# Explicit waits for the subject weights, register reads moved on DVE and PE, and a ScalarE copy moved ahead of a conversion

## The chip, the cores and the metric

The kernel runs on one core of one Trainium2 chip. The metric is device time of one execution in microseconds (us). Engines are named PE (TensorE), DVE (VectorE), ACT (ScalarE), POOL (GpSimd) and SP (SyncE, which here only issues DMAs).

## The reference

A batch of 128 samples, each a 128 x 512 fp32 matrix x. Each sample passes four residual layers, and each layer picks its parameters by an id of that sample:

```python
def reference(x, subject, delta_t, category, language, ...):
    x = x + (einsum('bnh,boh->bno', x, W0[subject]) + b0[subject])      # 8 subjects, 512 x 512
    x = x + rotate_pairs(x, amplitude ** delta_t, frequency * delta_t)  # mixes neighbouring rows
    x = x + (einsum('bsd,bdh->bsh', x, W2[category]) + b2[category])    # 64 categories, 512 x 512
    h = relu(x @ W1[language] + b1[language])                           # 9 languages, 512 -> 128
    y = x + h @ Wup[language] + bup[language]                           # 128 -> 512
    return x + (layernorm(y) * gamma[language] + beta[language])
```

## The kernel before

**Order of samples.** The kernel first sorts the 128 samples by subject, so that the 1 MB matrix of a subject (W0) is fetched and converted once for each of the 8 subjects that occur. The ids stand in an SBUF table `ids`. An engine that needs one reads it into a register (`value_load`): `language_of` (L202), `is_first` (L205: whether this sample is the first of its subject), `ordinal_of` (L208: the how-manieth subject it is). In the profile such a read is three sequencer instructions: TENSOR_LOAD, FUSED_REGOPS and SEQ_ASSERT.

**One step per sample.** Every engine has its own program, an unrolled loop over the 128 places s of the sorted order, and the engines meet at semaphores. SP's program is the exception: it is a loop in hardware of 12 steps a turn. Within a step:

- PE, in this order: `l0_front(s+1)` (first part of the subject product of the next sample, L740 and L744), `l2(s)` (the category product, L779, L783, L789), `l0_back(s+1)` (L751, L757), `transpose_x3(s)` (L799), `up(s-1)` (L818), `rotate(s+1)` (L768), `down(s)` (L809).
- The 512-wide products run on fp32r operands split in a high and a low part. ACT makes the high part of each weight (`round_w2` L486, `convert_w0` L462 and L463), DVE the low part by a subtraction (`rest_of_w2` L629, `split_w0` L610). W2 is new in each step, W0 only in 8 of the 128.
- DVE, in this order: `rest_of_x2T(s)` (L644), `rest_of_w2` twice (L629), `make_mix(s+1)` (L604), `centre(s-2)` (L668), `finish_l2(s)` (L651), `finish_norm(s-2)` (L679), `finish_l0(s+1)` (L637), `statistics(s-1)` (L657, L659, L661), and then `rest_of_w0(s+2)` under an `If`.
- ACT, in this order: `relu_hT(s-1)` (L500), `round_x(s+2)` (L458), `make_diag(s+2)` (L451), `round_w2(s+1)` (L486), `round_w0(s+2)` under an `If`, `copy_x3T(s)` (L507), `round_x2T(s+1)` (L493).
- POOL adds the identity to each arriving weight (`fold_w2` L375, `fold_w0` L369), makes the low part of x (L381), adds biases (L398, L405) and makes the inverse deviation (L391).
- SP fetches W2 three steps ahead (L264), and x, b2, W1 and, where a subject begins, W0; it stores the result.

**Where the registers are read.** DVE reads `is_first(s+2)` in the middle of its step, behind `make_mix`, and branches on it at the end of the step (L618). PE reads the language of `up` at the top of the step (L202). PE does not read the ordinal. That W0 of a new subject is converted before `l0_front` uses it follows from the order on ACT: the copy of x3T, which `down(s)` waits for, stands behind `round_w0(s+2)`.

Of the kernel before, what the change touches and what calls it, by code (L numbers as in the profile page):

```python
# [18 lines left out]
def conditioned_residual_stack(  # L19
# [28 lines left out]
    LAST = B - 1  # L48
# [4 lines left out]
    with ctx:  # L53
# [104 lines left out]
        w0_lo_made = sem("w0_lo_made")  # L158
# [278 lines left out]
        @block.scalar  # L437
        def _(act):

            act.wait_ge(angles_reduced, 1)  # L440
            act.activation(sine, angle_sin, ACT.Sin).then_inc(trig_made, 1)
            act.wait_ge(angles_reduced, 2)
            act.activation(cosine, angle_cos, ACT.Sin).then_inc(trig_made, 1)
            act.wait_ge(coef_made, 2)
            act.wait_ge(consts_made, 3)

            def make_diag(s):

                if s >= 1:
                    act.wait_ge(mix_made, s)  # L450
                act.activation(ps_diag[:, :], ident[:, :], ACT.Copy, scale=cos1[:, s:s + 1]).then_inc(diag_made, 1)  # L451

            def round_x(s):

                if s >= 2:
                    act.wait_ge(l0_done, s - 1)
                act.wait_ge(x_loaded[s % XB], landed(s, XB))
                act.activation(x_hi[s % 2][:, :], x_in[s % XB][:, :], ACT.Copy).then_inc(x_hi_made, 1)  # L458

            def convert_w0():  # L460
                for n, half in enumerate(halves):
                    act.activation(w0_hi[:, half], w0_in[:, half], ACT.Copy).then_inc(w0_hi_made[n], 1)  # L462
                act.activation(b0_sb[:, :], b0_in[:, :], ACT.Copy).then_inc(b0_made, 1)  # L463

            def round_w0(s):

                if s == 0:
                    act.wait_ge(w0_folded, 1)
                    convert_w0()
                    return  # L470
                first = is_first(act, s)
                with act.If(first):
                    ordinal = ordinal_of(act, s)
                    act.wait_ge(w0_folded, ordinal)
                    act.wait_ge(l0_done, s)
                    act.wait_ge(x1_made, s)
                    convert_w0()

            def round_w2(s, n):

                if n == 0:
                    act.wait_ge(w2_folded, s + 1)
                    if s >= 1:
                        act.wait_ge(w2_lo_made, 2 * s)
                        act.wait_ge(l2_hi_done, s)
                act.activation(w2_hi[:, halves[n]], w2_in[s % WB][:, halves[n]], ACT.Copy).then_inc(w2_hi_made, 1)  # L486

            def round_x2T(s):

                if s >= 1:  # L490
                    act.wait_ge(l2_done, s)
                act.wait_ge(mix_done, s + 1)
                act.activation(x2T_hi[:, :], ps_mix[:, :], ACT.Copy).then_inc(x2T_hi_made, 1)  # L493

            def relu_hT(s, lang):

                if s >= 1:
                    act.wait_ge(up_done, s)
                act.wait_ge(hT_done, s + 1)
                act.activation(hT[:, :], ps_hT[:, :], ACT.Relu, bias=b1_sb[:, bass.ds(lang, 1)]).then_inc(hT_made, 1)  # L500

            def copy_x3T(s):

                if s >= 1:
                    act.wait_ge(hT_done, s)
                act.wait_ge(x3T_done, s + 1)
                act.activation(x3T[:, :], ps_x3T[:, :], ACT.Copy).then_inc(x3T_made, 1)  # L507

            round_x(0)
            round_w0(0)  # L510
            make_diag(0)
            round_w2(0, 0)
            round_w2(0, 1)
            round_x(1)
            round_x2T(0)
            round_w0(1)
            make_diag(1)
            act.wait_ge(b1_loaded, 16)

            for s in range(B):  # L520
                if s >= 1:
                    relu_hT(s - 1, language_of(act, s - 1))
                if s < LAST - 1:
                    round_x(s + 2)
                    if s == X3B - 1:
                        act.wait_ge(coef_made, 4)
                    make_diag(s + 2)
                if s < LAST:
                    round_w2(s + 1, 0)
                    round_w2(s + 1, 1)  # L530
                if s < LAST - 1:
                    round_w0(s + 2)
                copy_x3T(s)
                if s < LAST:
                    round_x2T(s + 1)
            relu_hT(LAST, language_of(act, LAST))

        @block.vector
        def _(dve):
# [70 lines left out]
                    dve.tensor_tensor(w0_lo[:, half], w0_in[:, half], w0_hi[:, half].bitcast(fp32),  # L610
                                      ALU.subtract).then_inc(w0_lo_made, 1)

            def rest_of_w0(s, first):

                if s == 0:
                    split_w0(1)
                    return
                with dve.If(first):  # L618
                    ordinal = ordinal_of(dve, s)
                    dve.wait_ge(l0_done, s)  # L620
                    split_w0(ordinal)
# [58 lines left out]
                                         in1=x3[s % X3B][:, :], op0=ALU.mult, op1=ALU.add).then_inc(out_made, 1)  # L680

            make_mix(0)
            rest_of_w0(0, None)
            finish_l0(0)
            rest_of_w0(1, is_first(dve, 1))

            for s in range(B):
                rest_of_x2T(s)
                rest_of_w2(s, 0)
                rest_of_w2(s, 1)  # L690
                if s < LAST:
                    make_mix(s + 1)
                first = is_first(dve, s + 2) if s < LAST - 1 else None
                if s == 2:
                    dve.wait_ge(gamma_loaded, 16)
                if s >= 2:
                    centre(s - 2)
                finish_l2(s)
                if s >= 2:
                    finish_norm(s - 2)  # L700
                if s < LAST:
                    finish_l0(s + 1)
                if s == X3B - 2:

                    dve.wait_ge(power_made, 3)
                    coefficients(slice(SOON, B))
                    dve.wait_ge(coef_made, 4)
                if s >= 1:
                    statistics(s - 1)
                if s < LAST - 1:  # L710
                    rest_of_w0(s + 2, first)
            centre(LAST - 1)
            finish_norm(LAST - 1)
            statistics(LAST)
# [4 lines left out]
        def _(pe):  # L719
# [6 lines left out]
            pe.matmul(ps_mix[:, 0:B], dt_wide, onehot, start=True, stop=True).then_inc(sorted_done, 1)  # L726
            pe.wait_ge(ids_made, 2)

            def l0_front(s):

                if s == 0:
                    pe.wait_ge(w0_hi_made[0], 1)
                    pe.wait_ge(w0_hi_made[1], 1)
                if s == 1:
                    pe.wait_ge(diag_made, 2)
                if s >= 1:
                    pe.wait_ge(x1_made, s)
                pe.wait_ge(x_hi_made, s + 1)
                for c in range(C):
                    pe.matmul(ps_l0[:, :], x_hi[s % 2][:, c * N:(c + 1) * N], w0_hi[:, c * D:(c + 1) * D],  # L740
                              start=(c == 0), stop=False)
                pe.wait_ge(x_lo_made, s + 1)
                for c in range(C // 2):
                    pe.matmul(ps_l0[:, :], x_lo[s % 2][:, c * N:(c + 1) * N], w0_hi[:, c * D:(c + 1) * D],  # L744
                              start=False, stop=False)

            def l0_back(s):


                for c in range(C // 2, C):  # L750
                    pe.matmul(ps_l0[:, :], x_lo[s % 2][:, c * N:(c + 1) * N], w0_hi[:, c * D:(c + 1) * D],  # L751
                              start=False, stop=False)
                if s == 0:
                    pe.wait_ge(b0_made, 2)
                    pe.wait_ge(w0_lo_made, 4)
                for c in range(C):
                    mm = pe.matmul(ps_l0[:, :], x_hi[s % 2][:, c * N:(c + 1) * N], w0_lo[:, c * D:(c + 1) * D],  # L757
                                   start=False, stop=(c == C - 1))
                mm.then_inc(l0_done, 1)
# [60 lines left out]

            pe.wait_ge(dt_made, 1)
            pe.wait_ge(consts_made, 3)
            l0_front(0)
            l0_back(0)
            rotate(0)

            for s in range(B):
                lang_before = language_of(pe, s - 1) if s >= 1 else None
                if s < LAST:
                    l0_front(s + 1)  # L830
                l2(s)
                if s < LAST:
                    l0_back(s + 1)
                transpose_x3(s)
                if s == 1:
                    pe.wait_ge(wup_loaded, 16)
                if s >= 1:
                    up(s - 1, lang_before)
                if s < LAST:
                    rotate(s + 1)  # L840
                down(s)
# [51 lines left out]
```

## Time and profile before

| | |
|---|---|
| median of 3 runs | 1206.43 us (1205.06 to 1209.34) |
| the profiled execution | 1206.43 us |
| its span, first to last instruction | 1204.6 us |
| mean granted TensorE clock | 0.984 |
| PE busy | 1133.4 us (94%) |
| DVE busy | 1025.5 us (85%) |
| POOL busy | 865.6 us (72%) |
| ACT busy | 583.4 us (48%) |
| chain that ended last | SPq 37%, PE 34%, issue 18%, DVE 5% |

The profiled execution lies at the median of the runs. The span leaves out 1.8 us of that execution's time at its ends. Busy time does not include the instructions of an engine's sequencer: register reads, branches, semaphore waits and the issue of DMAs. They are marked with a q behind the engine (DVEq, PEldq). PE's weight loads (PEld) are listed apart from its matmuls and overlap with them. The chain is followed back from the last instruction, and each share tells how long it ran through that engine.

### The profile page before, as it was taken

Reading aid. Unit: us, or ns where it says so; the run is one execution under the profiler, and the core shown is the slowest. Engines: PE = TensorE matmul, PEld = TensorE weight load, DVE = VectorE, ACT = ScalarE, POOL = GpSimd, SP = SyncE. Lnnn points to the kernel's source line nnn. Section 1 sums busy time; section 2 is a strip of 40 time slices with the busy share of each in tenths; the row PEclk is TensorE's granted clock in tenths of the full one; section 3 lists DMA queues with packets and bytes.
Section 4 is the critical chain, followed back from the end, with each engine's and each line's share of the span. In section 5 each row is a group of like instructions: output and inputs, shape, how many; then the busy total and the mean of one; then the engine's idle time right before and its main releaser. Section 6 shows DMA issues by size and latency. Waiting matters only on the chain.

```text
span 1204.6 us, 27886 instructions
## 1 busy us (share of the span) xinstructions
PE 1133.4 (94%) x5902; PEld 913.2 (76%) x5902; DVE 1025.5 (85%) x1465; ACT 583.4 (48%) x923; POOL 865.6 (72%) x792
## 2 busy tenths in 40 slices
PE   1899999999989999999998999989999999999996
PEld 1678878878768887877886788778787887777874
DVE  3398888998888898898888888988888888898887
ACT  2345455455455555445454545445445544544542
POOL 3966667886676677668767666876766677768884
PEclk9899999999999999999999899999998999999999
DMA  6967776777787687767767786787678678867772
GB/s 241 426 225 233 254 258 211 238 253 221 224 291 238 208 261 263 252 213 239 251 215 274 231 259 208 232 286 239 211 249 280 208 237 247 275 214 247 243 252 79
DMA packets 96407, 291.70 MB, mean 242 GB/s; under 512 B 11584, under 2 KB 11712, under 8 KB 78272
## 3 DMA queue, kind: packets, MB, share of 16 engines
q1 hardware_dynamic: 96192, 289.52, 73.3%
q14 instruction: 164, 1.34, 0.3%
q8 instruction: 51, 0.84, 0.3%
HBM read 255.93 MB, written 33.55 MB: 240 GB/s over the span
## 4 chain that ended last, share of the span: by engine, by line
SPq 37%; PE 34%; issue 18%; DVE 5%; DMA 2%; POOL 2%; DVEq 1%; ACT 1%; POOLq 0%; ACTq 0%
SPq L193 6%; SPq L199 5%; SPq L205 5%; PE ps_l L789 4%; PE ps_l L757 4%; PE ps_l L740 4%; PE ps_l L779 4%; PE ps_y L818 3%; PE ps_l L783 3%; PE ps_hT L809 3%; PE ps_mix L768 3%; SPq L196 3%; SPq L208 3%; SPq L202 3%; SPq L286 3%
## 5 line engine op out<-in xcount | busy, mean ns | idle before, releaser
L629 DVE TENSOR_TENSOR w_lo<-w_in,w_hi 128x1024 fp32r<-128x1024 f32 x256 | 330.2, 1330 | 0.0
L381 POOL TENSOR_TENSOR x_lo<-x_in,x_hi 128x512 fp32r<-128x512 f32 x128 | 166.0, 1297 | 160.4 <-DVE w_lo L629 157.1
L486 ACT ACTIVATE w_hi<-w_in 128x1024 fp32r<-128x1024 f32 x256 | 255.3, 1045 | 12.4 <-PE ps_l L783 12.4
L375 POOL TENSOR_TENSOR w_in<-w_in,ident 128x512 f32<-128x512 f32 x128 | 164.3, 1284 | 65.2 <-DMA w_in<-W 64.8
L451 ACT ACTIVATE ps_diag<-ident,cos 128x128 f32<-128x128 f32 x128 | 47.6, 372 | 304.9 <-DVE mix L604 304.6
L405 POOL TENSOR_TENSOR x<-x,beta_sb 128x512 f32<-128x512 f32 x128 | 174.3, 1361 | 28.9 <-POOL x3b L398 28.9
L768 PEld LDWEIGHTS ps_mix<-mix,x 128*128 128x128 f32 x1024 | 132.7, 191 | 73.4 <-issue 69.5
L398 POOL TENSOR_TENSOR x3b<-x,bup_sb 128x512 f32<-128x512 f32 x128 | 169.0, 1320 | 9.6 <-DVE x L651 9.6
L740 PE MATMUL ps_l<-w_hi,x_hi 128*128 128x512 f32 x512 | 154.8, 425 | 15.4 <-ACT w_hi L462 14.1
L789 PE MATMUL ps_l<-w_lo,x2T_hi 128*128 128x512 f32 x512 | 147.7, 401 | 11.6 <-DVE w_lo L629 11.4
L809 PE MATMUL ps_hT<-x3T,w_in 128*128 128x128 f32 x1024 | 138.7, 279 | 13.8 <-ACT x3T L507 13.8
L657 DVE TENSOR_TENSOR ps_y<-ps_y,x3b 128x512 f32<-128x512 f32 x128 | 89.5, 699 | 70.4 <-PE ps_y L818 68.8
L493 ACT ACTIVATE x2T_hi<-ps_mix 128x512 fp32r<-128x512 f32 x128 | 76.3, 596 | 145.5 <-PE ps_mix L768 145.5
L768 PE MATMUL ps_mix<-mix,x 128*128 128x128 f32 x1024 | 136.1, 276 | 7.8 <-DVE x L637 7.6
L779 PE MATMUL ps_l<-w_hi,x2T_hi 128*128 128x512 f32 x512 | 141.0, 398 | 0.0
L809 PEld LDWEIGHTS ps_hT<-x3T,w_in 128*128 128x128 f32 x1024 | 127.0, 195 | 15.7 <-issue 15.7
L757 PE MATMUL ps_l<-w_lo,x_hi 128*128 128x512 f32 x512 | 138.4, 392 | 0.0
L783 PE MATMUL ps_l<-w_hi,x2T_lo 128*128 128x512 f32 x512 | 138.1, 392 | 0.2 <-DVE x2T_lo L644 0.2
L818 PE MATMUL ps_y<-wup_sb,hT 128*128 x256 | 131.1, 594 | 0.8 <-ACT hT L500 0.8
L789 PEld LDWEIGHTS ps_l<-w_lo,x2T_hi 128*128 128x128 f32 x512 | 92.7, 189 | 45.8 <-DVE w_lo L629 29.3
L391 POOL TENSOR_TENSOR rstd<-var_eps,minus_half 128x1 f32<-128x1 f32 x128 | 107.5, 840 | 18.9
L651 DVE TENSOR_TENSOR x<-ps_l,b_in 128x512 f32<-128x512 f32 x128 | 88.5, 692 | 34.3 <-PE ps_l L789 33.8
(82 smaller groups left out, 1713.6 us busy)
## 6 DMA issues: line engine op xcount, KB each, us to landing
w_in<-W SPq DMA_DIRECT2D x128, 1024.0 KB, 6.3
b_in<-b SPq DMA_DIRECT2D x136, 256.0 KB, 5.8
x_in<-xT SPq DMA_DIRECT2D x128, 256.0 KB, 4.8
w_in<-W SPq DMA_DIRECT2D x128, 256.0 KB, 2.7
out<-yb SPq DMA_DIRECT2D x128, 256.0 KB, 5.4
w_in<-W0T SPq DMA_DIRECT2D x8, 1024.0 KB, 4.9
bup_sb<-bup SPq DMA_DIRECT2D x1, 2560.0 KB, 8.8
wup_sb<-Wup SPq DMA_DIRECT2D x1, 2560.0 KB, 10.6
```

Of the source, the lines that this page charges most:

```text
L398: pool.tensor_tensor(x3b[s % 2][:, :], x3[s % X3B][:, :], bup_sb[:, bass.ds(lang * D, D)], ALU.add)\
L405: pool.tensor_tensor(x3[s % X3B][:, :], x3[s % X3B][:, :], beta_sb[:, bass.ds(lang * D, D)], ALU.add)\
L486: act.activation(w2_hi[:, halves[n]], w2_in[s % WB][:, halves[n]], ACT.Copy).then_inc(w2_hi_made, 1)
L629: dve.tensor_tensor(w2_lo[:, half], w2_in[s % WB][:, half], w2_hi[:, half].bitcast(fp32), ALU.subtract).then_inc(w2_lo_made, 1)
L740: pe.matmul(ps_l0[:, :], x_hi[s % 2][:, c * N:(c + 1) * N], w0_hi[:, c * D:(c + 1) * D], start=(c == 0), stop=False)
L757: mm = pe.matmul(ps_l0[:, :], x_hi[s % 2][:, c * N:(c + 1) * N], w0_lo[:, c * D:(c + 1) * D], start=False, stop=(c == C - 1))
L768: mm = pe.matmul(ps_mix[:, c * N:(c + 1) * N], x1[:, c * P:(c + 1) * P], mix[:, :], start=True, stop=True)
L779: pe.matmul(ps_l2[:, :], x2T_hi[:, c * N:(c + 1) * N], w2_hi[:, c * D:(c + 1) * D], start=(c == 0), stop=False)
L783: mm = pe.matmul(ps_l2[:, :], x2T_lo[:, c * N:(c + 1) * N], w2_hi[:, c * D:(c + 1) * D], start=False, stop=False)
L789: mm = pe.matmul(ps_l2[:, :], x2T_hi[:, c * N:(c + 1) * N], w2_lo[:, c * D:(c + 1) * D], start=False, stop=(c == C - 1))
L809: mm = pe.matmul(ps_hT[:, :], w1_in[s % 2][:, c * A:(c + 1) * A], x3T[:, c * N:(c + 1) * N], start=(c == 0), stop=(c == C - 1))
L818: pe.matmul(ps_y[s % 2][:, :], hT[:, :], wup_sb[:, bass.ds(lang * D, D)], start=True, stop=True)\
```

## The change

Four things are done to the kernel.

1. On ACT `copy_x3T(s)` stands ahead of `round_w0(s+2)` instead of behind it.
2. On DVE `is_first(s+2)` is read inside `rest_of_w0`, at the end of the step just ahead of the branch, instead of in the middle of the step.
3. PE reads `ordinal_of(s+1)` at the top of each step, and the product of the subject waits in each step for `w0_hi_made` (two semaphores), `b0_made` and `w0_lo_made` against values of that register. Before, these waits stood in step 0 alone (and one on `diag_made` in step 1).
4. On PE the read of the language moves from the top of the step to behind `l2(s)`.

```diff
                     round_w2(s + 1, 0)
                     round_w2(s + 1, 1)
+                copy_x3T(s)
                 if s < LAST - 1:
                     round_w0(s + 2)
-                copy_x3T(s)
...
-            def rest_of_w0(s, first):
+            def rest_of_w0(s):
                 if s == 0:
                     split_w0(1)
                     return
+                first = is_first(dve, s)
                 with dve.If(first):
...
                 if s < LAST:
                     make_mix(s + 1)
-                first = is_first(dve, s + 2) if s < LAST - 1 else None
...
                 if s >= 1:
                     statistics(s - 1)
                 if s < LAST - 1:
-                    rest_of_w0(s + 2, first)
+                    rest_of_w0(s + 2)
...
-            def l0_front(s):
-                if s == 0:
-                    pe.wait_ge(w0_hi_made[0], 1)
-                    pe.wait_ge(w0_hi_made[1], 1)
-                if s == 1:
-                    pe.wait_ge(diag_made, 2)
+            def l0_front(s, ordinal):
+                pe.wait_ge(w0_hi_made[0], ordinal)
+                pe.wait_ge(w0_hi_made[1], ordinal)
                 if s >= 1:
                     pe.wait_ge(x1_made, s)
...
-            def l0_back(s):
+            def l0_back(s, ordinal):
                 for c in range(C // 2, C):
                     pe.matmul(ps_l0[:, :], x_lo[s % 2][:, c * N:(c + 1) * N], w0_hi[:, c * D:(c + 1) * D],
                               start=False, stop=False)
-                if s == 0:
-                    pe.wait_ge(b0_made, 2)
-                    pe.wait_ge(w0_lo_made, 4)
+                pe.wait_ge(b0_made, ordinal + 1)
+                pe.wait_ge(w0_lo_made, 2 * ordinal + 2)
...
             for s in range(B):
+                if s < LAST:
+                    ordinal = ordinal_of(pe, s + 1)
+                    l0_front(s + 1, ordinal)
+                l2(s)
                 lang_before = language_of(pe, s - 1) if s >= 1 else None
                 if s < LAST:
-                    l0_front(s + 1)
-                l2(s)
-                if s < LAST:
-                    l0_back(s + 1)
+                    l0_back(s + 1, ordinal)
                 transpose_x3(s)
```

## Rows read from the trace of the kernel before

**Rows 1.** Instructions of the transpose L799, four a step, whole run.

```profile
L799 PE MATMUL ps_x3T<-ident,x x512: 270/272/303, 43.4 to 1193.0; 128*128 128x128 f32 x171
```

**Rows 2.** Waits over the run: us in total, times, longest.

```profile
POOL w_in L375 <- DMA w_in<-W: 64.8, 55, 4.3
...
PEld ps_l L789 <- DVE w_lo L629: 29.3, 50, 1.9
...
PE ps_hT L809 <- ACT x3T L507: 13.8, 7, 2.0
```

**Rows 3.** Timeline of a step without a new subject: start, us, what.

```profile
612.53 0.58 PEld L799 LDWEIGHTS ps_x3T<-ident,x 128*128 128x128 f32 x4
612.76 0.60 PE L799 MATMUL ps_x3T<-ident,x 128*128 128x128 f32 x4
...
614.33 0.70 DVE L657 TENSOR_TENSOR ps_y<-ps_y,x3b 128x512 f32<-128x512 f32 x1 [0.60 <-PE ps_y L818]
...
615.21 0.60 ACT L493 ACTIVATE x2T_hi<-ps_mix 128x512 fp32r<-128x512 f32 x1 [1.15 <-PE ps_mix L768]
...
615.76 1.17 PE L740 MATMUL ps_l<-w_hi,x_hi 128*128 128x512 f32 x4
615.79 0.18 DVE L661 BATCH_NORM_AGGREGATE mean_var<-stats 128x2 f32<-128x6 f32 x1
616.08 0.69 DVE L644 TENSOR_TENSOR x2T_lo<-ps_mix,x2T_hi 128x512 fp32r<-128x512 f32 x1
...
616.69 2.35 DVE L629 TENSOR_TENSOR w_lo<-w_in,w_hi 128x1024 fp32r<-128x1024 f32 x2
...
621.30 0.60 PE L799 MATMUL ps_x3T<-ident,x 128*128 128x128 f32 x4
```

**Rows 4.** DVE's branch in that same step, ns and start.

```profile
L618 DVEq COMPARE_BRANCH  x1: 56/56/56, 615.8 to 615.8; - x1
```

**Rows 5.** Chain of waits, DVE's register reads: start, us, what.

```profile
167.71 0.31 DVEq L205
...
168.32 0.31 DVEq L202
```

**Rows 6.** PE's language read and the next wait, same step.

```profile
L202 PEldq TENSOR_LOAD <-ids x1: 298/298/298, 614.2 to 614.2; - x1
...
L738 PEldq EVENT_SEMAPHORE  x1: 51/51/51, 614.9 to 614.9; - x1
```

**Rows 7.** PE's next wait L777 in step 0.

```profile
L777 PEldq EVENT_SEMAPHORE  x1: 51/51/51, 36.3 to 36.3; - x1
```

**Rows 8.** Timeline of step 0, where L740 waits for `diag_made`.

```profile
35.62 0.69 DVE L644 TENSOR_TENSOR x2T_lo<-ps_mix,x2T_hi 128x512 fp32r<-128x512 f32 x1 [1.94 <-ACT x2T_hi L493]
...
36.33 0.93 PEld L740 LDWEIGHTS ps_l<-w_hi,x_hi 128*128 128x128 f32 x3 [1.57 <-ACT ps_diag L451]
```

**Rows 9.** Timeline of a step with a new subject.

```profile
1049.44 0.60 PE L799 MATMUL ps_x3T<-ident,x 128*128 128x128 f32 x4
...
1053.27 3.32 DVE L610 TENSOR_TENSOR w_lo<-w_in,w_hi 128x1024 fp32r<-128x1024 f32 x2 [0.61 <-issue]
...
1057.11 2.34 DVE L629 TENSOR_TENSOR w_lo<-w_in,w_hi 128x1024 fp32r<-128x1024 f32 x2
...
1059.51 0.73 PE L789 MATMUL ps_l<-w_lo,x2T_hi 128*128 128x512 f32 x2 [0.40 <-DVE w_lo L629]
...
1060.08 0.62 PE L751 MATMUL ps_l<-w_hi,x_lo 128*128 128x512 f32 x2
...
1061.46 0.60 PE L799 MATMUL ps_x3T<-ident,x 128*128 128x128 f32 x4
```

**Rows 10.** SP's issues of W2 in three steps running.

```profile
605.88 0.33 SPq L264 DMA_DIRECT2D w_in<-W  x1
...
614.37 0.33 SPq L264 DMA_DIRECT2D w_in<-W  x1
...
627.35 0.35 SPq L264 DMA_DIRECT2D w_in<-W  x1
```

More of the change, by code:

```diff
@@ L682, in _ @@
             make_mix(0)
-            rest_of_w0(0, None)
+            rest_of_w0(0)
             finish_l0(0)
-            rest_of_w0(1, is_first(dve, 1))
+            rest_of_w0(1)
             for s in range(B):
@@ L822, in _ @@
             pe.wait_ge(consts_made, 3)
-            l0_front(0)
-            l0_back(0)
+            l0_front(0, 1)
+            l0_back(0, 1)
             rotate(0)
             for s in range(B):
+                if s < LAST:
+                    ordinal = ordinal_of(pe, s + 1)
+                    l0_front(s + 1, ordinal)
+                l2(s)
                 lang_before = language_of(pe, s - 1) if s >= 1 else None
                 if s < LAST:
-                    l0_front(s + 1)
-                l2(s)
-                if s < LAST:
-                    l0_back(s + 1)
+                    l0_back(s + 1, ordinal)
                 transpose_x3(s)
```

## The prediction

> **What bounds the kernel now.** I read the page first: PE is busy for 94% of the span, so a delay of PE should cost its full length. I then read the timeline of one step without a new subject to see who waits for whom. From one transpose to the next it lasts 621.30 - 612.76 = 8.54 us, with no gap worth the name on PE [rows 3]. The 128 steps run from 43.4 to 1192.7 us (the last of the four transposes starts at 1193.0, some 0.3 behind the first), 1149.3 us for 127 of them [rows 1], and 127 x 8.55 would be 1086. So 63 us stand above the plain pace. Read by eye from the starts of L799, 7 steps with a new subject hold some 35 of them (the one shown lasts 1061.46 - 1049.44 = 12.02 [rows 9]), the two or three first steps some 7, and the other 118 steps some 21.
>
> Those 21 us come from SP. It issues W2 every 8.49 us (605.88 to 614.37), as slow as PE itself, and at a turn of its loop it takes 627.35 - 614.37 = 12.98 us [rows 10]. That is 8.9 us a step over 12 steps. SP thus falls some 4.5 us back at each turn and catches up only in the steps with a new subject. While it is late POOL stands before its fold (64.8 us in 55 steps), and the lateness passes by way of ACT and DVE to PE, which waits at L789 for the low half of W2 (29.3 us, 50 times) [rows 2].
>
> The reader is to see next how little slack the loop of DVE and PE has. PE's `up` releases L657 on DVE; from L657 to L661 615.79 - 614.33 = 1.46; L661 to L644 0.29; L644 to the end of both L629 616.69 + 2.35 - 616.08 = 2.96 [rows 3]. Where PE waits for it, L789 follows 0.06 behind (1057.11 + 2.34 = 1059.45 to 1059.51), and then 1.95 to the transpose [rows 9]. From the transpose to L657 614.33 - 612.76 = 1.57 [rows 3]. Sum 8.29. The loop is only 0.26 us shorter than the step.
>
> **DVE's register read.** A read behind another starts 0.61 later (167.71 to 168.32) [rows 5]; with the few long ones I take 0.63. In the middle of the step it is covered, as DVE then works on 2.35 us of L629. At its new place nothing covers it. The branch L618 starts at 615.8, with L661, and so only when the wait of L661 has ended [rows 4, 3]: DVE's sequencer did not get past an instruction that still waited. The input of L644 has been there since 615.21 + 0.60 = 615.81 [rows 3]. So L644 starts 0.63 later, at 616.71. The same exposure is seen in the step with a new subject, where a read of the ordinal at this place leaves DVE idle for 0.61 us before L610 [rows 9]. Of 0.63, 0.26 is slack: +0.37 a step. Bounds: 0, if the read runs during L659, and 0.63, if the slack is gone.
>
> The Trainium skill (Perfetto Trace Analysis, DVE / Act Engine Instruction) says that the sequencer is ready for the next instruction once one is pushed into the wait queue, before its semaphores are met. By that the read would run in the 0.7 us of L659 and cost nothing. The rows speak against it, since L618 would have started at about 615.1 and not at 615.8.
>
> **PE's two reads.** The read at the top of the step changes only its register. It starts at 614.2 and the next wait at 614.9 [rows 6], while L740 starts at 615.76 [rows 3]; two more waits of 0.05 us, some 0.13 each with their gaps, still fit. Cost 0. The read of the language behind `l2` is another matter. The last wait in `l2` is the one of L789 for the low half of W2. Does PE's sequencer get past it? In step 0 L740 waits for `diag_made`, and the next wait L777 starts only at 36.3, with the weight load of L740 at 36.33, though what L777 waits for was there at 35.6, when DVE started on it [rows 7, 8]. So it stays behind the waiting instruction. With DVE late, PE then waits in every step at L789, and the queue behind it is empty. Let T be the end of L629. L789 starts at T + 0.06, the read takes until T + 0.06 + 0.65 (0.7 by rows 6, 0.61 by rows 5), the weight load of L751 leads its matmul by 0.23 as that of L799 does [rows 3], and I allow 0.03 for the release, so L751 starts at T + 0.97. Now it starts at 1060.08 = T + 0.63 [rows 9]. That is +0.34 a step. Bounds: 0 (the sequencer runs ahead) and 0.65 (nothing of the read is covered). The waits for `b0_made` and `w0_lo_made` stand behind two matmuls L751 of 0.46 us together; four instructions of some 0.1 each just fit. I take 0 and keep 0.2 as their upper bound. Queued behind all this are the back part of the subject product, the transposes and `up`, and so L657: it is all in the loop.
>
> The new step is 8.29 + 0.63 + 0.34 = 9.26 instead of 8.55: +0.71, times 118 is **+84 us**.
>
> **What is given back.** At 9.26 us a step SP (8.9 on average) has slack. It wins 0.7 us a step and is level again before its next turn, so I let 17 of the 21 us vanish: **-17**.
>
> **ACT's order, and the steps with a new subject.** In a plain step ACT is idle for 1.15 us before L493 [rows 3], which covers the read and the branch that now stand behind the copy (some 0.8). In 7 steps the copy no longer waits for the conversion of W0, and PE loses its wait of 13.8 us in total at L809 [rows 2]. But what ends such a step is DVE: L610 from 1053.27 to 1056.6, L644, L629 to 1059.45, and then PE waits 0.40 at L789 [rows 9]. An earlier `down` does not make L610 earlier, and L610 gets a second read ahead of it. By the same terms these steps grow by 0.63 + 0.34 where DVE bounds them already, and shrink by up to 1 where PE does; W0 comes earlier because SP is not late. Together **-4**.
>
> Step 0 loses the wait for `diag_made`, 1.57 us at most [rows 8], but the first steps end on transfers: 0.
>
> Sum against the profiled span: 1204.6 + 84 - 17 - 4 = 1267.6, and 1.8 outside it: **1269 us**. The profiled execution is the median one, so nothing is added.
>
> **The rivals.**
>
> A. DVE's read is exposed, PE's is not (its sequencer runs ahead, or L789 seldom waits). The step is 8.29 + 0.63 = 8.92, +0.37, times 118 is 44. SP, at 8.9, wins little: -9. 1206.4 + 44 - 9 - 4 = 1237.
>
> B. Both are covered, and the earlier copy pays: the wait of 13.8 us at L809 goes. For it speaks that PE is busy 94%; against it that DVE ends those steps. 1206.4 - 13.8 = 1193. This is the one that ends faster. It decides if L644 keeps its 0.29 us behind L661. The rule of the page above leads here; the rows give it little.
>
> C. Both are covered and the copy is worth nothing, as DVE or SP ends the steps: 1206, within 3.6 us. With the language read half exposed it would be 0.1 a step, 1218.
>
> D. More is exposed than I take: the waits against registers add 0.2, or the reads are slower where their engine is otherwise free. +0.2 to 0.3 a step is 24 to 35 us: 1300.
>
> **How the numbers follow.** My forecast 0.62, A 0.17, B 0.05, C 0.08, D 0.08. The range must reach A below and half of D above: 1230 to 1292. A run of this kernel can't tell less than about 0.3% (3.6 us) from no change. Faster is B, 0.05; same is most of C, 0.05; slower is the rest, 0.90.
>
> **What would show it.** In a plain step: 9.2 to 9.3 us between transposes; L661 to L644 0.9 instead of 0.29, with DVE idle by "issue"; nearly 120 waits of PE at L789 for L629; a gap of 0.3 to 0.4 before L751 by "issue"; POOL's 64.8 us at L375 mostly gone; no wait at L809 for the copy. Wrong would be: L644 close behind L661 (the sequencer runs ahead on DVE), or L751 straight behind L789 (it does on PE). Then the time is one of the rivals'.

## The result and the profile after

The changed kernel takes 1251.71 us (median of 4 runs, 1249.67 to 1252.8), the kernel before on the same chip 1207.51 us (1205.06 to 1209.34). The ratio is 1.0368, with a 95% interval of 1.0354 to 1.0382: 3.7% slower. The profiled execution spans 1250.2 us against 1204.6, so the two traces hold 45.6 us of difference.

Waits over the whole run of the changed kernel (us in total, times, longest). Its L645, L784, L747 are L644, L789, L751 of before, and further down L630, L662, L794 are L629, L661, L799.

```profile
DVE x2T_lo L645 <- issue: 94.3, 116, 1.6
PEld ps_l L784 <- DVE w_lo L630: 80.8, 154, 1.6
...
PEld ps_l L747 <- issue: 42.5, 125, 0.4
...
POOL w_in L375 <- DMA w_in<-W: 3.7, 4, 1.9
```

The first two rows answer to [rows 2], where PE's wait for the low half of W2 was 29.3 us in 50 times. DVE now idles ahead of L645 for no reason but its own sequencer ("issue"), PE waits for DVE in every step (a step can hold two such waits), and behind that wait it idles again ahead of L747 for its sequencer. The last row is the other side: POOL hardly ever waits for W2 now, 3.7 us instead of 64.8.

The timeline of one step of the changed kernel, to be laid beside [rows 3]:

```profile
610.60 0.60 PE L794 MATMUL ps_x3T<-ident,x 128*128 128x128 f32 x4
...
613.63 0.18 DVE L662 BATCH_NORM_AGGREGATE mean_var<-stats 128x2 f32<-128x6 f32 x1
...
614.53 0.69 DVE L645 TENSOR_TENSOR x2T_lo<-ps_mix,x2T_hi 128x512 fp32r<-128x512 f32 x1 [0.72 <-issue]
...
615.14 2.35 DVE L630 TENSOR_TENSOR w_lo<-w_in,w_hi 128x1024 fp32r<-128x1024 f32 x2
...
617.54 0.30 PEld L784 LDWEIGHTS ps_l<-w_lo,x2T_hi 128*128 128x128 f32 x2 [0.29 <-DVE w_lo L630]
...
618.20 0.30 PEld L747 LDWEIGHTS ps_l<-w_hi,x_lo 128*128 128x128 f32 x2 [0.36 <-issue]
618.21 0.72 PE L747 MATMUL ps_l<-w_hi,x_lo 128*128 128x512 f32 x2
...
619.69 0.60 PE L794 MATMUL ps_x3T<-ident,x 128*128 128x128 f32 x4
```

The step lasts 619.69 - 610.60 = 9.09 us. L662 to L645 is 0.90 instead of 0.29. L630 ends at T = 617.49 (615.14 + 2.35), and the transpose follows 2.20 behind T; in [rows 9], where PE had also waited, it was 2.01.

The two register reads of that step, first DVE's and then PE's:

```profile
L205 DVEq TENSOR_LOAD <-ids x1: 301/301/301, 613.6 to 613.6; - x1
```

```profile
L202 PEldq TENSOR_LOAD <-ids x1: 315/315/315, 617.5 to 617.5; - x1
```

DVE's read starts with L662 (613.63), PE's with the weight load of L784 (617.54) that had waited for L630. Neither sequencer went ahead of the instruction that waited.

For an account of the whole, I took the start of the first transpose of every step in each trace, and sorted the steps into the 118 plain ones, the 7 with a new subject, and the first ones.

| span, us | before | after | difference |
|---|---|---|---|
| 118 plain steps at their median | 118 x 8.55 = 1009.0 | 118 x 9.09 = 1072.6 | +63.6 |
| what plain steps take above their median | 22.5 | 13.6 | -8.9 |
| 7 steps with a new subject | 94.6 | 86.2 | -8.4 |
| first steps and the tail | 78.5 | 77.8 | -0.7 |
| sum | 1204.6 | 1250.2 | +45.6 |

### The profile page after: what moved, and what is told of

The parts are those of the page before. It is cut to its first block, busy times and chain, and to the rows that moved or that the text cites. A ratio compares the mean times of both kernels' runs of the same rounds, so it can differ in the third digit from the quotient of the medians.

```text
span 1250.2 us, 28648 instructions
## 1 busy us (share of the span) xinstructions
PE 1175.2 (94%) x5902; PEld 886.8 (71%) x5902; DVE 990.5 (79%) x1465; ACT 582.2 (47%) x923; POOL 783.6 (63%) x792
## 4 chain that ended last, share of the span: by engine, by line
PE 53%; DVE 24%; issue 12%; DVEq 8%; DMA 1%; POOL 1%; SPq 0%; POOLq 0%; ACT 0%; ACTq 0%
DVE w_lo L630 11%; PE ps_l L752 9%; PE ps_l L784 9%; PE ps_y L813 9%; PE ps_l L747 6%; DVE ps_y L658 5%; DVE stats L660 5%; PE ps_x3T L794 4%; DVEq L202 3%; DVEq L205 3%; PE ps_l L774 3%; PE ps_l L737 3%; PE ps_l L778 3%; PE ps_mix L763 3%; PE ps_hT L804 3%
## 5 line engine op out<-in xcount | busy, mean ns | idle before, releaser
L630 DVE TENSOR_TENSOR w_lo<-w_in,w_hi 128x1024 fp32r<-128x1024 f32 x256 | 304.1, 1229 | 0.0
L784 PE MATMUL ps_l<-w_lo,x2T_hi 128*128 128x512 f32 x512 | 174.5, 424 | 19.5 <-DVE w_lo L630 15.2
L405 POOL TENSOR_TENSOR x<-x,beta_sb 128x512 f32<-128x512 f32 x128 | 162.9, 1272 | 28.9 <-POOL x3b L398 28.7
L737 PE MATMUL ps_l<-w_hi,x_hi 128*128 128x512 f32 x512 | 150.5, 416 | 20.1 <-ACT w_hi L462 14.2
L398 POOL TENSOR_TENSOR x3b<-x,bup_sb 128x512 f32<-128x512 f32 x128 | 163.3, 1276 | 8.2 <-DVE x L652 8.2
L375 POOL TENSOR_TENSOR w_in<-w_in,ident 128x512 f32<-128x512 f32 x128 | 165.5, 1293 | 3.9 <-DMA w_in<-W 3.7
L645 DVE TENSOR_TENSOR x2T_lo<-ps_mix,x2T_hi 128x512 fp32r<-128x512 f32 x128 | 88.5, 691 | 99.8 <-issue 94.3
L784 PEld LDWEIGHTS ps_l<-w_lo,x2T_hi 128*128 128x128 f32 x512 | 84.1, 188 | 89.0 <-DVE w_lo L630 80.8
L804 PE MATMUL ps_hT<-x3T,w_in 128*128 128x128 f32 x1024 | 135.3, 275 | 0.0
L778 PEld LDWEIGHTS ps_l<-w_hi,x2T_lo 128*128 128x128 f32 x512 | 95.3, 188 | 34.1 <-DVE x2T_lo L645 14.6
```

The costliest lines, as they stand in the source:

```text
L375: pool.tensor_tensor(diagonal_of(w2_in[s % WB]), diagonal_of(w2_in[s % WB]), ident[:, :].unsqueeze(1).broadcast_to([P, C, P]), ALU.add).th ...
L630: dve.tensor_tensor(w2_lo[:, half], w2_in[s % WB][:, half], w2_hi[:, half].bitcast(fp32), ALU.subtract).then_inc(w2_lo_made, 1)
L778: mm = pe.matmul(ps_l2[:, :], x2T_lo[:, c * N:(c + 1) * N], w2_hi[:, c * D:(c + 1) * D], start=False, stop=False)
L784: mm = pe.matmul(ps_l2[:, :], x2T_hi[:, c * N:(c + 1) * N], w2_lo[:, c * D:(c + 1) * D], start=False, stop=(c == C - 1))
L804: mm = pe.matmul(ps_hT[:, :], w1_in[s % 2][:, c * A:(c + 1) * A], x3T[:, c * N:(c + 1) * N], start=(c == 0), stop=(c == C - 1))
```

## The experiments

Twelve kernels ran in three sets of four; each set has its own runs of the kernel before (medians 1210.4, 1212.7 and 1212.6 us), to which its ratios go. "Above" is what the 118 plain steps take above 118 times their median; the last three columns are read from the profiled execution of each run.

| run | time, us | ratio, 95% interval | plain step | above | 7 new subjects |
|---|---|---|---|---|---|
| before | 1207.5 | 1 | 8.55 | 22.5 | 94.6 |
| changed | 1251.7 | 1.0368 (1.0354 to 1.0382) | 9.09 | 13.6 | 86.2 |
| e1 | 1212.0 | 1.0021 (1.0003 to 1.0038) | 8.60 | 30.6 | 91.7 |
| e2 | 1233.9 | 1.0193 (1.0176 to 1.0210) | 8.92 | 15.1 | 86.6 |
| e3 | 1215.1 | 1.0044 (1.0027 to 1.0061) | 8.68 | 20.1 | 91.6 |
| e4 | 1189.2 | 0.9827 (0.9802 to 0.9852) | 8.55 | 8.5 | 93.2 |
| e5 | 1212.4 | 0.9999 (0.9982 to 1.0015) | 8.55 | 31.7 | 91.6 |
| e6 | 1230.3 | 1.0148 (1.0120 to 1.0175) | 8.91 | 11.4 | 87.5 |
| e7 | 1214.4 | 1.0016 (0.9999 to 1.0033) | 8.55 | 27.8 | 98.6 |
| e8 | 1178.7 | 0.9726 (0.9700 to 0.9753) | 8.55 | 5.9 | 83.2 |
| e9 | 1182.1 | 0.9725 (0.9690 to 0.9759) | 8.55 | 8.4 | 89.8 |
| e10 | 1245.8 | 1.0262 (1.0229 to 1.0296) | 9.08 | 8.6 | 84.3 |
| e11 | 1183.9 | 0.9751 (0.9718 to 0.9785) | 8.55 | 5.3 | 90.5 |
| e12 | 1177.9 | 0.9703 (0.9671 to 0.9735) | 8.55 | 5.6 | 83.8 |

### Which read costs what

**e1**, DVE's read back in the middle of its step:

```diff
                 if s < LAST:
                     make_mix(s + 1)
+                first = is_first(dve, s + 2) if s < LAST - 1 else None
...
                 if s < LAST - 1:
-                    rest_of_w0(s + 2)
+                    rest_of_w0(s + 2, first)
```

> The changed kernel with DVE's read of is_first back in the middle of its step; all else as changed. Theory (PE's language read costs only where DVE is late at L789): plain step 8.55 to 8.60 us, the low half of W2 is ready 0.38 us before PE needs it, and the read behind it is nearly covered; time 1200 to 1209. Rival 1 (the two reads cost independently of each other, PE's share of the 0.54 us a step being some 0.16): plain step 8.71 or more, time about 1220. Rival 2 (neither read matters, but the new waits against a register on PE and the new order on ACT do): time stays at 1245 or more.

The plain step falls from 9.09 to 8.60. PE's language read stands where the change put it and costs 0.05 instead of what it cost in the changed kernel: it is dear only where DVE is late. The idle time of PE behind the wait points the same way, 27.0 us in 60 steps instead of 42.5 in 125 (L749 is L747 of the changed kernel):

```profile
PEld ps_l L749 <- issue: 27.0, 60, 1.2
```

Rivals 1 and 2 fall. The time, 1212.0, is above the expected 1200 to 1209; the plain steps hold 30.6 us above their median, where the kernel before holds 22.5. The profiled execution took 1216.9 us, 4.9 above the median of this kernel's runs, so the 30.6 is on the high side. The same excess stands in e5, and e8 shows where it comes from.

**e2**, PE's language read back at the top:

```diff
             for s in range(B):
+                lang_before = language_of(pe, s - 1) if s >= 1 else None
                 if s < LAST:
                     ordinal = ordinal_of(pe, s + 1)
                     l0_front(s + 1, ordinal)
                 l2(s)
-                lang_before = language_of(pe, s - 1) if s >= 1 else None
```

> The changed kernel with PE's read of the language back at the top of the step; DVE's read stays exposed. Theory: plain step 8.29 + 0.61 = 8.90 to 8.93 us, PE still waits at L789 in nearly every step, no gap of PE behind it; time about 1252 - 118 x 0.17 = 1232 (1226 to 1238). Rival 1 (all of the loss is DVE's read, PE's read is covered): plain step stays at 9.09, time 1250. Rival 2 (PE's read costs the forecast 0.34 a step): plain step 8.75, time 1212.

8.92 us: DVE's read alone costs 8.92 - 8.55 = 0.37, PE's behind it 9.09 - 8.92 = 0.17. Time and step are in the range of the theory, and both rivals fall.

**e3**, both reads back:

> Both reads back at their old places; what stays of the change is the order on ACT, the read of the ordinal at the top of PE's step and the four waits against a register. Theory (those cost nothing, the two reads were all of the loss): plain step 8.55 us; the 7 steps with a new subject keep what they won in the changed kernel (some 8 us together), so 1197 to 1205, a little under the kernel before. Rival 1 (SP sets the pace and takes it back): 1205 to 1210, no difference. Rival 2 (the register waits cost 0.1 to 0.2 us a step): 1215 or more.

Missed: 1215.1 us and a plain step of 8.68. With the ordinal read added by the change, PE now has two reads at the top, and they just outlast what is queued on PE. The trace of e3 (L739 is L740 of before), PE's sequencer in one step and its waits over the run:

```profile
L202 PEldq TENSOR_LOAD <-ids x1: 301/301/301, 618.2 to 618.2; - x1
```

```profile
L208 PEldq TENSOR_LOAD <-ids x1: 297/297/297, 618.8 to 618.8; - x1
```

```profile
PEld ps_l L739 <- issue: 23.3, 25, 14.6
```

The second read starts at 618.8, and the weight load of L739 at 619.71. The last row (14.6 of it at the start of the run) leaves 24 times 0.36 us. These 24 gaps do not account for a median of 118 steps; how the rest of the 0.13 comes about was not followed up. What shows that the place of the two reads causes it is e5, which moves one of them.

**e5**, the changed kernel with DVE's read back as in e1 and the language read between `l0_front` and `l2`, so that it differs from e3 in the place of this read alone:

```diff
                     l0_front(s + 1, ordinal)
+                lang_before = language_of(pe, s - 1) if s >= 1 else None
                 l2(s)
-                lang_before = language_of(pe, s - 1) if s >= 1 else None
```

> The changed kernel with DVE's read back in the middle of its step and PE's language read between l0_front and l2: PE reads one register at each of two places, neither of them behind the wait of L789, and keeps all four waits against a register. Theory (a read costs only where nothing is queued ahead of it; the run with both reads at the top of PE's step lost because two reads and the waits there, 2 x 0.64 + 0.3 us, just outlast what is queued): plain step 8.55 us, no issue gap at L739, steps with a new subject about 91 us together; time 1198 to 1206, at or under the kernel before. Rival (the register waits cost 0.1 us a step wherever the reads stand): plain step 8.65 or more, 1212 to 1218.

The plain step is 8.55, with the same reads and all register waits of the changed kernel. So those waits cost nothing in a plain step, and a read costs nothing at a place where matmuls are queued ahead of it. The time, though, is 1212.4 and not 1206 or less: the plain steps hold 31.7 us above their median. All plain steps of e3 together take 1044 us and those of e5 1041, so the median step makes e3 look dearer than it is.

**e6**, the changed kernel with the language read behind `l0_back`; DVE's read stays exposed:

```diff
-                lang_before = language_of(pe, s - 1) if s >= 1 else None
                 if s < LAST:
                     l0_back(s + 1, ordinal)
+                lang_before = language_of(pe, s - 1) if s >= 1 else None
```

> The changed kernel with PE's language read moved from ahead of l0_back to behind it, so that six matmuls stand between the wait of L789 and the read. DVE's read stays exposed. Theory (PE's sequencer stays behind the instruction that waits, so the read is exposed only for what is not queued ahead of it): no gap at L747, plain step 8.90 to 8.93, time 1229 to 1236. Rival (a second read in a step costs PE time wherever it stands): plain step stays 9.09, 1248 to 1252.

8.91 us, 1230.3 us. Its timeline:

```profile
612.78 2.35 DVE L630 TENSOR_TENSOR w_lo<-w_in,w_hi 128x1024 fp32r<-128x1024 f32 x2
```

```profile
614.51 1.41 PE L784 MATMUL ps_l<-w_lo,x2T_hi 128*128 128x512 f32 x4
615.75 0.63 PE L747 MATMUL ps_l<-w_hi,x_lo 128*128 128x512 f32 x2
...
617.14 0.60 PE L794 MATMUL ps_x3T<-ident,x 128*128 128x128 f32 x4
```

T = 615.13; L747 follows at T + 0.62 and the transpose at T + 2.01, as in [rows 9]. The same read, six matmuls further on, is free: it is its place behind the wait that costs, since the sequencer starts it only when the wait ends.

### Why the plain steps are not the whole time

**e4**, the kernel before with a longer loop on SP:

```diff
-        PERIOD, AHEAD = 12, 4
+        PERIOD, AHEAD = 24, 4
```

> The kernel before with SP's hardware loop of 24 steps a turn instead of 12, so 5 turns instead of 10; nothing else. Theory (the 21 us above the plain pace come from SP being late after each turn): about half of them go, 1195 to 1201, and POOL's waits for W2 at L375 fall from 64.8 us to some 30. Rival (they have another cause): no change, 1206 to 1209.

A gain of 1.7%, more than expected: 1189.2 us. The rival falls. "Above" goes from 22.5 to 8.5, by more than the half that the theory gave it, and POOL's waits from 64.8 us to

```profile
POOL w_in L375 <- DMA w_in<-W: 26.1, 27, 2.3
```

**e8**, e5 with a loop of 60 steps:

> The run e5_lang_before_l2 with SP's hardware loop of 60 steps a turn instead of 12 (2 turns). Theory (each turn makes SP some 4.5 us late and that lateness ends on PE): the excess of the 118 plain steps over the median falls from some 20 us to some 5, POOL's waits for W2 at L375 to 10 to 25 us; time 1178 to 1188. Rival (longer turns cost as much by instruction fetch): 1195 or more.

2.7% faster than the kernel before, as expected, with 5.9 us above instead of 31.7: nearly all that kept e5 from being faster was SP's lateness. **e9**, the kernel before with 60:

> The kernel before with SP's hardware loop of 60 steps a turn instead of 12 (2 turns). Theory: SP's lateness is nearly gone, plain steps hold at most 5 us above 8.55 each; the 7 steps with a new subject stay near 93 us together, as nothing of the change is in; ratio to the kernel before 0.978 to 0.984, and some 7 us above the version with the new order on ACT. Rival (the copy's place is worth nothing once SP is not late): equal to that version, 0.973.

The ratio, 0.9725, misses the expected 0.978 to 0.984 on the fast side: the longer loop brings the kernel before as much as it brings e5. Its profiled execution took 1187.9 us, 5.8 above the median of its runs, so its 8.4 us above and its 89.8 us are on the high side.

**e10**, the changed kernel with 60:

> The changed kernel with SP's loop of 60 steps a turn. Theory (in the changed kernel SP already has slack, so the give-back of the forecast is spent): it gains little, 2 to 7 us against its 1.0368, so a ratio of 1.030 to 1.036; plain step stays 9.09. Rival (SP's turns still cost the changed kernel as much as the kernel before): ratio 1.015 to 1.02.

The ratio misses the expected 1.030 to 1.036: 1.0262. The time is 5.9 us below that of the changed kernel (1251.7 to 1245.8), inside the expected 2 to 7, but the changed kernel was not run in this set, in which the kernel before took 1212.6 us instead of 1207.5. By the ratios the gain is 1.1%, some 13 us. So it lies between 6 and 13 us, and which of the two is nearer is not shown. Either is far less than the 30.5 us (1212.6 to 1182.1) of the kernel before, and the rival, 1.015 to 1.02, falls.

### What the order on ACT is worth

**e7**, e5 with the copy behind `round_w0` again:

```diff
-                copy_x3T(s)
                 if s < LAST - 1:
                     round_w0(s + 2)
+                copy_x3T(s)
```

> The run e5_lang_before_l2 with one thing undone: on ACT the copy of x3T stands behind round_w0 again, as in the kernel before. Theory: what the new order on ACT brings is confined to the 7 steps with a new subject; plain steps as in e5 (8.55), the 7 steps 92 to 96 us together instead of some 91, PE's waits at the down product for the copy are back (about 14 us); time 0 to 5 us above e5. Rival 1 (DVE ends these steps, so the copy's place is worth nothing): same time and the same sum of the 7 steps. Rival 2 (the full wait of 13.8 us comes back): 10 us or more above e5.

PE's wait is back (L806 is L809 of before),

```profile
PE ps_hT L806 <- ACT x3T L507: 13.8, 7, 2.0
```

and the 7 steps take 98.6 us, above the expected 92 to 96, instead of 91.6. Yet the time is only 2.0 us above that of e5, inside the intervals: the plain steps hold 27.8 us above their median instead of 31.7. I read this as SP, late either way, taking back much of what the steps with a new subject win; the next pair bears it out.

**e11** and **e12**, the same pair with SP's loop of 60, side by side:

> The version with DVE's read in the middle, PE's language read ahead of l2 and SP's loop of 60, with the copy of x3T on ACT behind round_w0 again. Theory (with SP out of the way, the order on ACT is worth what PE no longer waits): the 7 steps with a new subject take 6 to 12 us more together, the time is 5 to 12 us above that of the version with the copy first. Rival (DVE's L610 ends these steps): within 2 us.

> The version with DVE's read in the middle, PE's language read ahead of l2, SP's loop of 60 and the copy first, run again beside the three others for a direct comparison: ratio to the kernel before 0.970 to 0.976.

Now 6.0 us apart (1183.9 and 1177.9), with 90.5 against 83.8 us in the 7 steps: once SP is out of the way, the new order on ACT is worth what the steps win. e9 and e12, which differ in the same order and in the reads, lie 4.2 us apart, where 7 were expected, but the runs of e9 alone spread over 9 us.

The order on ACT also changes the clock that PE is granted. The same step with a new subject in e11: a stretch of it (its length, the busy times of PE, PEld, DVE, ACT and POOL, the granted clock, the DMA share and GB/s), and a product of PE in it.

```profile
652.10:658.70 6.60, 5.03 (x16) 4.38 (x17) 6.12 (x5) 2.80 (x6) 4.29 (x4) 0.50 0.93 290
```

```profile
653.67 2.05 PE L806 MATMUL ps_hT<-x3T,w_in 128*128 128x128 f32 x8 [1.99 <-ACT x3T L507]
```

And that product in e12:

```profile
648.67 1.06 PE L806 MATMUL ps_hT<-x3T,w_in 128*128 128x128 f32 x8
```

In e11 PE stands idle for 2.11 us for DVE and, one group of matmuls later, for 1.99 us for the copy; the granted clock falls to 0.50, the lower of its two levels (1.2 GHz), and the same eight matmuls take 2.05 us instead of 1.06. In e12 PE stands 1.75 us for DVE and not at all for the copy, and the clock stays at 1.00. The trace of e11 holds 24 us at the lower clock in its steps, that of e12 none; the kernel before holds 24 us and the changed kernel 3, all in steps with a new subject. So the 6.0 us hold both the wait and the clock; they were not separated.

e12 is also the fastest version run. It keeps the change's order on ACT and its explicit waits, reads each register where work is queued ahead, and turns SP's loop twice.

## Why the prediction came out as it did

The sign, the place of the loss and the range held; one term of the sum was twice its true size (20 us too much), one gave back 8 us too much, and one gave back 4 us too little. These errors cancel in part, and the time by itself would not have decided for the forecast: 1251.7 lies 17 us below it and 15 us above rival A (1237). It is e2 and e6 that decide, since both undo the exposure of PE's read and shorten the step by 0.17 and 0.18 us.

- **Step and loop.** The loop of 8.29 us and its slack of 0.26 agree with the runs in which DVE's read alone is exposed: e2 gives 8.92 and e6 8.91, against 8.29 + 0.63.
- **DVE's read, +0.37.** Measured 0.37 (e2 to before), with L644 0.90 behind L661. The rule of the Trainium skill (Perfetto Trace Analysis, DVE / Act Engine Instruction), that the sequencer moves on once an instruction is in the wait queue, is not what this trace shows at these places: DVE's read starts at 613.6, with L662. By that rule e2 would have had no loss, and it is 1.9% slower.
- **PE's read, +0.34. This step failed in size:** 0.17 (changed to e2). L747 did not start at T + 0.97 but at 618.21 = T + 0.72. I had put the matmul 0.23 behind its weight load, as in [rows 3]; with PE's queue empty, the two rows of L747 above start at 618.20 and 618.21. The records of the next matmuls then lie wider apart, so that 0.19 is left at the transpose. The sequencer's hold was right (e1, e6). Times 118 this term was 20 us too large, all of the miss in the median step.
- **Waits against registers, 0.** Right in plain steps: e5.
- **Given back, -17.** Net -8.9. SP's lateness did go (3.7 us of waits at L375), but the read that DVE now does uncovered does not always take 0.3:

```profile
L205 DVEq TENSOR_LOAD <-ids x127: 299/307/1227, 33.2 to 1224.5; - x127
```

  15 of the 127 took over 0.4 us, 8.2 us more than 15 of 0.3 together, and the 12 plain steps that hold one lie 7.0 us above the median. Before, reads as long (1.1 us) were hidden behind L629. I had taken the median plus 0.02.
- **Steps with a new subject, -4.** Measured -8.4. The last of them in the changed kernel:

```profile
1090.39 0.60 PE L794 MATMUL ps_x3T<-ident,x 128*128 128x128 f32 x4
...
1102.27 0.60 PE L794 MATMUL ps_x3T<-ident,x 128*128 128x128 f32 x4
```

```profile
1094.84 2.36 DVE L610 TENSOR_TENSOR w_lo<-w_in,w_hi 128x1024 fp32r<-128x1024 f32 x2 [1.24 <-issue]
```

  DVE idles 1.24 instead of 0.61 before L610, as forecast, but the two L610 take 2.36 us instead of 3.32 [rows 9], and the step lasts 11.88 us against 12.02. The step of [rows 9] was among the shortest of the seven, which took 11.8 to 15.7 us: in five of them, though not in it, the granted clock fell to its lower level, which I had not looked at. In the changed kernel one of the seven loses the clock. Before, 8 of the 14 L610 of these steps are slowed (1.48 us and more instead of 1.22), in the changed kernel none. How much of the 8.4 us is the clock, the copy and L610 was not separated.
- **Sum:** forecast 84 - 17 - 4 = 63; measured 63.6 - 8.9 - 8.4 - 0.7 = 45.6.

Rival B, in which the earlier copy pays, names something real (e11 and e12), but only 6.0 of its 13.8 us arrive, and before SP's loop was mended almost nothing did (2.0 us, inside the intervals).

## What to carry to other kernels

A register read cost DVE and PE about 0.6 us of their sequencers here, and it was free only where that much work was queued ahead of it and no wait stood just in front; place reads behind long instructions, not at the end of a chain of short dependent ones. Work out the loop that closes over two engines before moving anything: here 0.26 us of slack decided what 0.61 us would cost, and the second read became dear only once the first had used that slack up. Look at the engine that only issues DMAs as one that can set the pace: it was as slow as PE, and a longer loop on it gave the kernel before 2.7%, five times what the new order on ACT gave. And where steps of one kind differ by some us, look at the granted clock of each before taking one of them as the pattern.

## What the runs showed of the hardware that was not expected

I had taken SP's lateness to reach PE as a mere delay of the weights. In the kernel before it does more. Timeline of a step after a turn of SP's loop:

```profile
308.12 1.29 POOL L375 TENSOR_TENSOR w_in<-w_in,ident 128x512 f32<-128x512 f32 x1 [4.28 <-DMA w_in<-W]
...
308.66 4.07 DVE L629 TENSOR_TENSOR w_lo<-w_in,w_hi 128x1024 fp32r<-128x1024 f32 x2
309.38 2.27 POOL L398 TENSOR_TENSOR x3b<-x,bup_sb 128x512 f32<-128x512 f32 x1
...
312.79 0.73 PE L789 MATMUL ps_l<-w_lo,x2T_hi 128*128 128x512 f32 x2 [1.16 <-DVE w_lo L629]
```

POOL's fold is 4.28 us late, so its work falls on DVE's subtractions. The two L629 take 4.07 us instead of 2.35 and L398 2.27 instead of 1.27; PE waits 1.16. The fold itself, L375, keeps its 1.29 us though it overlaps too. In the whole run of the kernel before 45 of the 256 subtractions are slowed, by 29 us together, and all 45 overlap an instruction of POOL; in the changed kernel 4, by 3.3 us, and in e12 7. The Trainium skill (SBUF — State Buffer, Who interferes with whom) says that a VectorE instruction with both inputs in SBUF contends with a GpSimd instruction that reads SBUF. The trace agrees for L629, whose two inputs both stand in SBUF, and L398: while they overlap, both take longer. This was read from traces alone; no kernel was run that takes only this overlap away.

Second, the step of SP that holds a turn of its hardware loop takes 12.98 us instead of 8.49 [rows 10], 4.5 us more, and taking 8 of the 10 turns away gave the kernel before 2.7%.
